# An adaLN transformer block: modulation weights in bf16 slabs, and a new order for the weight casts and the weight re-layout

### What does this kernel compute?

```python
mod = (silu(c) @ wmod).reshape(8, 6, 1, -1)
sa, ca, ga, sb, cb, gb = (mod[:, i] for i in range(6))
ga = (2 * (ga >= 0) - 1) * maximum(abs(ga), 0.25)
gb = (2 * (gb >= 0) - 1) * maximum(abs(gb), 0.25)
h = layernorm(x) * (1 + ca) + sa
x = x + ga * attention(h, w_qkv, w_out)            # 16 heads of 128
h = layernorm(x) * (1 + cb) + sb
# feed-forward: 64 blocks of 128; a router keeps the top 16 of 64 per token
x = x + gb * ffn(h, gate_w, up_w, down_w, router_w1, router_w2)
```

### What does the change do?

The modulation weights now come on GpSimd's queue, in 96 slabs of 128 rows x 2048 columns (1 MB read), cast to bf16 on the way into a ring of two; each slab feeds four bf16 matmuls into four PSUM banks. The six rows are post-processed from the banks, one after the other; slabs 32 to 63 stand between the tiles of the first LayerNorm. The casts of w_qkv go behind the slabs (three chunks among the last 32, three after them), then w_out, gate_w, down_w (a plain cast) and up_w. The multiplication of down_w by gb is gone; gb is the scale of the activation that empties the down projection's banks. The re-layout steps are issued from a function, called from the loop over heads; they wait for the same things as before, and SyncE's queue holds nothing else there.

```diff
-    t_siluc = b.op("act", lambda e: e.activation(silu_c, c_sb, AF.Silu), "act")
-    for ch in cast_order:
-        cast_qkv_t[ch] = b.dma("gp", wqkv_bf[:, ch * 1024:(ch + 1) * 1024],
-                               wqkv_h[:, ch * 1024:(ch + 1) * 1024])
...
+    b.op("act", lambda e: e.activation(silu_c, c_sb, AF.Silu), "act")
+    t_siluc = b.op("act", lambda e: e.activation(silu_cb, c_sb, AF.Silu), "act")
+    def ring_slot(idx):
+        return R2[:, (idx % 2) * 2048:(idx % 2) * 2048 + 2048]
+    def mod_slab_dma(idx):
+        if idx >= 2:
+            b.wait("gp", "pe", slab_mm[idx - 2])
+        g, kc = divmod(idx, 16)
+        slab_tok[idx] = b.dma("gp", ring_slot(idx),
+                              wmod_h[kc * 128:(kc + 1) * 128,
+                                     g * 2048:(g + 1) * 2048])
+    def mod_slab_mms(idx):
+        g, kc = divmod(idx, 16)
+        slot = ring_slot(idx)
+        b.wait_tok("pe", slab_tok[idx])
...
+        for q in range(4):
...
+            b.op("pe", lambda e, o=bank(q)[0:1, :], l=silu_cb[:, kc:kc + 1],
+                 r=slot[:, q * 512:(q + 1) * 512], s=(kc == 0), p=(kc == 15):
+                 e.matmul(o, l, r, start=s, stop=p), "pe")
...
+    for idx in range(16):
+        mod_slab_dma(idx)
+        mod_slab_mms(idx)
+    t_bounce_pe = repl_from_banks(sa_repA, False, 0)
+    for idx in range(16, 32):
+        mod_slab_dma(idx)
+        mod_slab_mms(idx)
+    t_bounce_pe = repl_from_banks(ca1_repA, True, t_bounce_pe)
...
             tm_tile_to_fm(h_tm, R1v, i, t_app)
+            for s2 in range(2):
+                mod_slab_dma(32 + 2 * i + s2)
+                mod_slab_mms(32 + 2 * i + s2)
+            if i == 7:
+                toks_ga = gagb_post(0, t_bounce_pe)
...
+    for idx in range(64, 80):
+        mod_slab_dma(idx)
+        mod_slab_mms(idx)
+        if idx == 71:
+            for ch in (0, 2):
+                cast_qkv_t[ch] = b.dma(
+                    "gp", wqkv_bf[:, ch * 1024:(ch + 1) * 1024],
+                    wqkv_h[:, ch * 1024:(ch + 1) * 1024])
+    t_bounce_pe = repl_from_banks(cb1_rep, True, t_bounce_pe)
+    for idx in range(80, 96):
+        mod_slab_dma(idx)
+        mod_slab_mms(idx)
+        if idx == 87:
+            cast_qkv_t[4] = b.dma("gp", wqkv_bf[:, 4 * 1024:5 * 1024],
+                                  wqkv_h[:, 4 * 1024:5 * 1024])
+    toks_gb = gagb_post(1, t_bounce_pe)
...
+    for ch in (1, 3, 5):
+        cast_qkv_t[ch] = b.dma("gp", wqkv_bf[:, ch * 1024:(ch + 1) * 1024],
+                               wqkv_h[:, ch * 1024:(ch + 1) * 1024])
...
-    for k in range(256):
-        dc, part = k // 16, k % 16
...
-        t_in = b.dma("sp", wdf_in[pp],
-                     wd_h[dc * 128:(dc + 1) * 128, part * 512:(part + 1) * 512])
...
-        wdf_ts_t[k] = b.op("dve", lambda e, o=wdf_out[pp], i=wdf_in[pp],
-                           sc=gb_cols[:, dc:dc + 1]:
-                           e.tensor_scalar(o, i, sc, None, OP.mult), "dve")
-        b.wait("gp", "dve", wdf_ts_t[k])
-        wdf_out_t[k] = b.dma("gp", wd_bf[dc * 128:(dc + 1) * 128,
-                                         part * 512:(part + 1) * 512], wdf_out[pp])
...
+    for ch in range(16):
+        cast_t[("wg", ch)] = b.dma("gp", wg_bf[ch * 512:(ch + 1) * 512, :],
+                                   wg_h[ch * 512:(ch + 1) * 512, :])
+    for ch in range(8):
+        cast_t[("wd", ch)] = b.dma("gp", wd_bf[ch * 256:(ch + 1) * 256, :],
+                                   wd_h[ch * 256:(ch + 1) * 256, :])
+    for ch in range(16):
+        cast_t[("wu", ch)] = b.dma("gp", wu_bf[ch * 512:(ch + 1) * 512, :],
+                                   wu_h[ch * 512:(ch + 1) * 512, :])
...
         for h in range(H):
             emit_head(h)
+            if h >= 2:
+                while gu_k < min(128, (h - 1) * 12):
+                    gu_prep_step(gu_k)
+                    gu_k += 1
+            if h >= 12:
+                while wd_k < min(NB, (h - 11) * 16):
+                    wd_prep_step(wd_k)
+                    wd_k += 1
...
-                    t_ev = b.op("act", lambda e, s=bank(bkd):
-                                e.activation(dout_tile, s, AF.Copy), "act")
+                    t_ev = b.op("act", lambda e, s=bank(bkd),
+                                sc=gb_cols[:, dc:dc + 1]:
+                                e.activation(dout_tile, s, AF.Copy, scale=sc),
+                                "act")
```

More of the change, by code:

```diff
@@ L168, in build_nc @@
     silu_c = alloc("silu_c", [128, 16], F32).ap()
+    silu_cb = alloc("silu_cb", [128, 16], BF16).ap()
     ga_cols = alloc("ga_cols", [128, 16], F32).ap()
@@ L213, in fv @@
         return base[0:parts, el:el + 2 * n].bitcast(F32)
-    wmod_ring = fv(R2, 0, 6144)
     xbuf = fv(R2, 16384, 8192)
-    ca1_rep = fv(R2, 0, 2048)
-    sa_rep = fv(R2, 4096, 2048)
     sq_dummy = R2[:, 12288:14336]
@@ L222, in build_nc @@
     R2v = R2.rearrange("p (c t) -> p c t", c=16)
-    mod_raw = fv(A, 0, 12288, parts=1)
     PT = A[:, 0:4096]
@@ L257, in build_nc @@
     ca1_repA = fv(A, 4096, 2048)
[L258 to L263, removed]
     b.op("dve", lambda e: e.memset(ones_f, 1.0), "dve")
@@ L284, in build_nc @@
     b.wait("act", "dve", t_consts)
-    t_siluc = b.op("act", lambda e: e.activation(silu_c, c_sb, AF.Silu), "act")
-    cast_order = [0, 2, 4, 1, 3, 5]
-    cast_qkv_t = [None] * 6
-    for ch in cast_order:
-        cast_qkv_t[ch] = b.dma("gp", wqkv_bf[:, ch * 1024:(ch + 1) * 1024],
-                               wqkv_h[:, ch * 1024:(ch + 1) * 1024])
-    cast_wout_t = [b.dma("gp", wout_bf[:, ch * 1024:(ch + 1) * 1024],
-                         wout_h[:, ch * 1024:(ch + 1) * 1024]) for ch in range(2)]
@@ L295, in replicate @@
[L295 to L298, removed]
+    b.op("act", lambda e: e.activation(silu_c, c_sb, AF.Silu), "act")
+    t_siluc = b.op("act", lambda e: e.activation(silu_cb, c_sb, AF.Silu), "act")
+    slab_tok = {}
+    slab_mm = {}
+    def ring_slot(idx):
[7 more added lines that the diff above has]
+                                     g * 2048:(g + 1) * 2048])
@@ new lines, in mod_slab_mms @@
+    def mod_slab_mms(idx):
+        g, kc = divmod(idx, 16)
+        slot = ring_slot(idx)
+        b.wait_tok("pe", slab_tok[idx])
+        if idx == 0:
+            b.wait("pe", "act", t_siluc)
+        for q in range(4):
+            if kc == 0:
+                b.bank_acquire(q)
+            b.op("pe", lambda e, o=bank(q)[0:1, :], l=silu_cb[:, kc:kc + 1],
+                 r=slot[:, q * 512:(q + 1) * 512], s=(kc == 0), p=(kc == 15):
+                 e.matmul(o, l, r, start=s, stop=p), "pe")
+            if kc == 15:
+                b.bank_written(q)
+        slab_mm[idx] = b.cnt["pe"]
@@ new lines, in build_nc, with repl_from_banks @@
+    bounce = [fv(R2, 4096 + 1024 * j, 512)[0:1, :] for j in range(4)]
+    def repl_from_banks(dst_ap, plus1, pe_guard, dma_guard=None):
+        if pe_guard:
+            b.wait("dve", "pe", pe_guard)
+        if dma_guard is not None:
+            b.wait_tok("dve", dma_guard)
+        cp_t = [0] * 4
+        for q in range(4):
+            b.bank_read("dve", q)
+            cp_t[q] = b.op("dve", lambda e, d=bounce[q], s=bank(q)[0:1, :]:
+                           e.tensor_copy(d, s), "dve")
+            b.bank_read_done("dve", q)
+        for q in range(4):
+            bk = 6 + q % 2
@@ L299, in replicate @@
             b.bank_acquire(bk)
-            b.wait("pe", "dve", dep_val)
-            b.op("pe", lambda e, o=bank(bk), l=ones_f,
-                 r=row_ap[0:1, j * 512:(j + 1) * 512]:
+            b.wait("pe", "dve", cp_t[q])
+            b.op("pe", lambda e, o=bank(bk), l=ones_f, r=bounce[q]:
                  e.matmul(o, l, r, start=True, stop=True), "pe")
@@ L306, in replicate @@
             if plus1:
-                last = b.op("dve", lambda e, d=dst_ap[:, j * 512:(j + 1) * 512],
-                            s=bank(bk):
-                            e.tensor_scalar(d, s, 1.0, None, OP.add), "dve")
-            else:
-                last = b.op("dve", lambda e, d=dst_ap[:, j * 512:(j + 1) * 512],
-                            s=bank(bk): e.tensor_copy(d, s), "dve")
+                b.op("dve", lambda e, d=dst_ap[:, q * 512:(q + 1) * 512],
+                     s=bank(bk): e.tensor_scalar(d, s, 1.0, None, OP.add), "dve")
+            else:
+                b.op("dve", lambda e, d=dst_ap[:, q * 512:(q + 1) * 512],
+                     s=bank(bk): e.tensor_copy(d, s), "dve")
@@ L313, in replicate @@
             b.bank_read_done("dve", bk)
[L314 to L381, removed]
@@ L384, in build_nc, with gagb_post @@
-    t_cb1 = replicate(cb1_row, cb1_rep, t_modpost)
-    t_sbr = replicate(mod_sbv, sb_rep, t_modpost)
+        return b.cnt["pe"]
+    def gagb_post(row, pe_guard):
+        sgn_scr, sgn2, abs_scr, abs2 = bounce
+        if pe_guard:
+            b.wait("dve", "pe", pe_guard)
+            b.wait("act", "pe", pe_guard)
+        toks = []
+        for q in range(4):
```

(119 more changed lines are left out.)

### What did one profiled run look like?

The page is one execution under the profiler, slowest core; times in us unless marked ns, Lnnn a source line. Parts: engine busy times, 40 slices in busy tenths (PEclk is TensorE's granted clock), DMA queues, the critical chain, the costliest instruction groups (busy, mean ns, idle before and its releaser), DMA issues.

```text
span 8867.5 us, 78373 instructions; the slowest of 8 cores (8849.3 to 8867.5 us)
## 1 busy us (share of the span) xinstructions
PE 5511.9 (62%) x25649; PEld 2449.1 (28%) x25649; DVE 1437.0 (16%) x2499; ACT 1058.3 (12%) x1236; POOL 165.3 (2%) x307
## 2 busy tenths in 40 slices
PE   4311282203666667666632888958886788858888
PEld 0000011101443434343211333423333333323333
DVE  0000017221000000001025211032112221032210
ACT  0000001001333333332010000000000000000000
POOL 0000000221000000000000000000000000000000
PEclk6655695656888888887875999979998899979999
DMA  9999872655666665510011323412233232413234
GB/s 157 152 118 118 132 250 76 193 167 151 129 128 130 132 133 131 139 31 10 22 57 48 105 100 104 147 57 104 101 121 98 91 103 101 138 67 105 102 108 138
DMA packets 1158832, 996.12 MB, mean 112 GB/s; under 512 B 791666, under 2 KB 971954, under 8 KB 1152178
## 3 DMA queue, kind: packets, MB, share of 16 engines
q1 hardware_dynamic: 997632, 772.96, 31.0%
q0 software_dynamic: 31408, 134.24, 10.6%
q10 hardware_dynamic: 129412, 83.91, 3.3%
HBM read 839.97 MB, written 251.67 MB: 123 GB/s over the span
## 4 chain that ended last, share of the span: by engine, by line
PE 55%; DMA 14%; DVE 12%; another core or an unknown queue 6%; issue 6%; ACT 5%; DVEq 1%; ACTq 0%; POOLq 0%; POOL 0%; SPq 0%
PE PS L892 12%; PE PS L945 10%; PE PS L899 10%; PE PS L564 5%; DMA wd_bf<-A 4%; ACT A L598 4%; DMA R<-wmod 4%; PE PS L343 3%; PE PS L655 3%; PE PS L612 3%; PE PS L541 2%; DMA A<-wqkv_bf 2%; PE PS L589 2%; DVE dout_tile L911 2%
## 5 line engine op out<-in xcount | busy, mean ns | idle before, releaser
L892 PE MATMUL PS<-A 128*128 128x512 bf16 x4096 | 1116.0, 435 | 3.4 <-DMA A<-wgT 3.4
L343 PE MATMUL PS<-R,silu_c 128*1 128x512 f32 x768 | 444.4, 738 | 824.4 <-DMA R<-wmod 805.3
L945 PE MATMUL PS<-R,A 128*128 128x512 bf16 x4096 | 913.9, 387 | 52.2 <-DMA A<-wdT 33.3
L899 PE MATMUL PS<-A 128*128 128x512 bf16 x4096 | 925.8, 379 | 0.0
L589 PE MATMUL PS<-A 128*128 128x512 bf16 x1024 | 374.9, 473 | 845.4 <-DVE R L622 626.1
L598 ACT ACTIVATE A<-PS,cexp 128x1024 bf16<-128x1024 f32 x512 | 618.0, 1207 | 905.4 <-PE PS L589 867.4
L564 PE MATMUL PS<-R,A 128*128 128x512 bf16 x2048 | 516.1, 419 | 188.7 <-DMA A<-wqkv_bf 188.7
L892 PEld LDWEIGHTS PS<-A 128*128 128x128 bf16 x4096 | 426.3, 109 | 642.8 <-issue 328.9
L945 PEld LDWEIGHTS PS<-R,A 128*128 128x128 bf16 x4096 | 405.5, 99 | 557.9 <-issue 95.2
L899 PEld LDWEIGHTS PS<-A 128*128 128x128 bf16 x4096 | 400.8, 98 | 483.3
L911 DVE TENSOR_TENSOR dout_tile<-silu_sb,PS 128x512 bf16<-128x512 bf16 x256 | 176.0, 688 | 1829.9 <-PE PS L899 1772.7
(11 more groups left out here) (123 smaller groups left out, 2379.5 us busy)
## 6 DMA issues: line engine op xcount, KB each, us to landing
A<-wgT SPq DMA_DIRECT2D x256, 512.0 KB, 3.6
A<-wuT SPq DMA_DIRECT2D x256, 512.0 KB, 4.5
A<-wdT SPq DMA_DIRECT2D x128, 1024.0 KB, 5.4
R<-wmod SPq DMA_DIRECT2D x192, 512.0 KB, 5.7
A<-down_w SPq DMA_DIRECT2D x256, 256.0 KB, 2.9
wg_bf<-gate_w POOLq DMA_DIRECT2D x16, 2048.0 KB, 99.2
wu_bf<-up_w POOLq DMA_DIRECT2D x16, 2048.0 KB, 98.8
wd_bf<-A POOLq DMA_DIRECT2D x256, 128.0 KB, 3.0
```

The lines of the kernel that those rows point to most:

```text
L343: e.matmul(o, l, r, start=s, stop=p), "pe")
L892: e.matmul(o, l, r, start=s, stop=p), "pe")
L899: e.matmul(o, l, r, start=s, stop=p), "pe")
L945: e.matmul(o, l, r, start=s, stop=p), "pe")
```

### How fast was the old version?

| what | value |
|---|---|
| time before (median of 2 runs) | 9461.29 us (9407.14 to 9515.44) |
| the profiled execution's own time | 8869.04 us |
| its span, slowest core | 8867.5 us |
| spans of the eight cores | 8849.3 to 8867.5 us |
| TensorE matmul busy | 5511.9 us (62%) |
| VectorE busy | 1437.0 us (16%) |
| ScalarE busy | 1058.3 us (12%) |
| GpSimd busy | 165.3 us (2%) |
| moved by DMA | 996.12 MB, mean 112 GB/s |
| mean granted TensorE clock of the slowest core | 0.799 of full speed |

### What did the forecast say?

Until the heads, the kernel was taken as bound by DMA and order. 1200 us saved minus 500 given back made 700, taken off the longer timed runs: 8760 us, range 8330 to 9130.

### What happened to the run time?

The kernel now needs 3.8% less time.

| what | before | after |
|---|---|---|
| median of the timed runs | 9417.72 us (10 runs) | 8894.43 us (11 runs) |
| lowest timed run | 8877.67 us | 8527.49 us |
| profiled execution, its own time | 8869.04 us | 8634.93 us |
| its span, slowest core | 8867.5 us | 8633.0 us |
| its span, median of cores 0 to 3 | 8861.6 us | 8517.4 us |

The change makes the kernel faster: the ratio of after to before is 0.9621, with a 95% interval from 0.9495 to 0.9747. The lowest runs are 350 us apart.

The account below looks back on a forecast made before the run.

Parts of the forecast that it names:

- The heads start near 850 us instead of 2060, 1200 us saved: Before the heads: casts moved from in front of the modulation weights, fold removed, LayerNorm under the slabs; 1200 us earlier.
- A load beside casts costs 40 us more, about five heads run during the casts, 500 us are given back: In the heads: 2.5 unprefetched weight loads each, 40 us more per load, 100 per head; five heads cost 500 us.
- The re-layout begins in earnest near 2000 us, ends near 3700 and delays nothing: Weight re-layout during the heads: takes some 1700 us, had 940.2 us of slack, ends before the feed-forward near 4020.
- The feed-forward is unchanged: After the heads: the feed-forward, which can start near 4020 us, adds nothing to the saving or the loss.
- The casts slowed to twice their time, as the strongest way to no gain: Casts beside loads and re-layout end near 3050 us, re-layout near 4750, time stays 9460; chance of slower 0.03.

### Why was the prediction about right in the time and half wrong in the size?

The main cause of the measured outcome: the heads begin far earlier, and three loads of their weight columns give most of that back. On the slowest core of either kernel the first head's matmuls begin at 748 us instead of 1540, which is 792 us, and the first head's wait of 475.6 us for the folding of down_w is gone: 1268 us saved. Three loads beside the casts then took 55.9, 528.7 and 320.2 us, 905 together, where the same loads took 19 before: 886 us given back. 1268 - 886 is 382, and the second head begins 378 us earlier (1784.3 against 2162.8). On core 0 the last query and key projection ran 359 us earlier (3652.0 against 4011.0) and the span is 341 us shorter; the lowest timed runs are 350 us apart.

The loads are slow because the DMA engines took packets of the queues one for one (for 76 us of the last of these loads, three queues moved 316 packets each), and the change puts casts with packets of 32 KB beside loads of 256-byte packets. With the casts of gate_w, down_w and up_w cut into 2 KB rows, at the same bytes, the 528.7 us load took 54.4, and four of the kernel's cores ended at 8150 to 8199 us instead of about 8520.

The predicted time, 8760 us, lies 134 below the median of 8894, and the range held it; but the range was wide enough for any saving from 330 to 1130 us. The predicted saving did not come: 8760 from 9461 us is a ratio of 0.926, and 0.962 was measured; 700 us were forecast, and about 350 came.

Step by step:

- **The heads start near 850 us instead of 2060, 1200 us saved: about right, in part by luck.** The first head's load was issued at 694 us and its matmuls began at 748. The modulation loads, now alone on their queue until the w_qkv casts join, cost TensorE 271.3 us of waiting instead of 805.3, and the fold's 475.6 us wait is gone. But 2060 was not where the heads began before: the first head had done its projections and its first scores from 1540 to 1632 us, and then stood still until 2107. Counted from there, 1268 us were saved, and the error in the starting point hardly shows in the sum. Removing the fold alone gains little: the kernel then took 0.9834 of the time before, and its modulation lasted until 1599 us instead of 1282, beside the added casts of down_w. The new order with the fold kept was not run.
- **A load beside casts costs 40 us more, about five heads run during the casts, 500 us are given back: this is the term that was mis-sized.** The three loads cost 886 us more than before, and one head ran during the casts. The direction was right, from the right row: modulation tiles had waited 67.5 us at worst. But that price was taken per load, and it goes per packet. A modulation tile of 512 KB is 256 rows of 2 KB, so 67.5 us is 0.26 us per packet; a head's load of the same 512 KB is 2048 pieces of 256 bytes, and 2048 x 0.26 is 540 us. By the mean pace of the kernel before, 2592 such packets in 500 us beside the casts, it is some 395 us. Both are estimates, and both were in the trace of the kernel before.
- **The re-layout begins in earnest near 2000 us, ends near 3700 and delays nothing: right, though the forecast was some 200 us late.** Of its 192 steps it did one before 1784 us, whose transposing DMA landed after 542.3 us and whose scatter waited 292.7; its last scatter was issued at 3474 us, and SyncE's queue then waited 925.5 us for the second LayerNorm, about as long as before (940.2). The feed-forward itself began at 4471 us (core 0) instead of 4820, not near 4020 as the prediction had it; 700 off 4820 would be 4120.
- **The feed-forward is unchanged: right.** From the first router matmul to the end it took 4050.8 us on core 0 (4470.7 to 8521.5) against 4042.8 (4820.0 to 8862.8), so the scale on the activation costs little if anything.
- **The casts slowed to twice their time, as the strongest way to no gain: did not happen.** They kept 19 us per 4 MB read, and the DMA engines their 110 GB/s or so. It is the small loads that pay, not the casts.

Two other explanations were tried. That the casts' bytes fill the engines: with 2 KB packets 40.89 MB passed in 400 us instead of 43.68, and the wait fell tenfold. That loads stand behind a deep queue of casts: with two casts under way instead of up to five, a load still took 532.9 us, in a stretch where its queue moved 1963 packets and the casts' 1904. What stays open is the price beside small packets. With casts in packets of 2 KB and 1 KB, turns of one for one would give, by the casts' pace there, some 41 and 21 us a load (an estimate); 54.4 and 34 us were measured, and the casts moved 1.3 and 1.6 packets to one of the load.

The Trainium skill, on its page "DMA: Bandwidth & Descriptors", in the section "Queues, rings and completion order", says that each DMA engine goes round the queues that have work, a packet at a time. The counts here, 1608 packets to 1592, agree. That page of the Trainium skill adds that a packet typically holds 9 to 17 descriptors; here each 256-byte piece stood as a packet of its own against one packet of the casts of 32 KB, and no grouping of the small pieces shows.

### What carries over to other kernels?

Price a transfer that runs beside another queue by its packets, not by its bytes: the number of its pieces times the time of one packet of the neighbour. Here that gave the wait beside large packets within a tenth, and some 13 us too little beside small ones. The casts of contiguous blocks went in large packets here; cut such a copy into narrow column blocks where a latency-bound load runs beside it (528.7, 54.4 and 34 us per load for 32, 2 and 1 KB packets). Moving the load in fewer, longer pieces should help by the same count, but was not tried. And when a bulk transfer is moved off one critical path, look at which small loads it now stands beside.

### What did the runs show of the hardware that was not expected?

- A contiguous cast was moved in packets of 32 KB as written (43.68 MB in 1333 packets, beside 275 tiny ones), one with rows of 2 KB in packets of 2 KB (40.89 MB in 20239), and the pace hardly differed: 43.7, 40.9 and 39.5 MB in 400 us for 32, 2 and 1 KB.
- Queues of one core alternated so strictly (1608 packets to 1592; 316 each on three queues) that 0.5% of the engines' time (q10 above) went to the queue that TensorE was waiting for, while 98.5% went to casts that TensorE was not waiting for. With packets of 2 KB and 1 KB on the casts' side the turns were no longer that even.
- A bound of two casts under way left a load at 532.9 us while large casts were being moved.
